# Rows innermost in GpSimd's weight products, scores half a step ahead, value stores behind the key loads

### What does this kernel compute?

```python
for i in range(G):                      # 4 head groups of 32 channels, dilation 2*i + 1
    off = conv1x1(pconv(q_img, pconv_off_w[i]), w_off[i], b_off[i])
    k_list.append(deform_sample(kv[0, :, i], off, mask, dil, dil * PAD))
    v_list.append(deform_sample(kv[1, :, i], off, mask, dil, dil * PAD))
attn = softmax(einsum('bgnc,bgckn->bgnk', qf, ks_))
out = einsum('bgnk,bgckn->bgnc', attn, vs_)     # then w_proj, residual
# layer 1: LayerNorm, causal linear attention, then a routed mix of 8 experts (top 2)
```

### Which lines change?

GpSimd's `weigh` keeps its operands and its result, with the axes of window rows and taps exchanged, so that six rows instead of nine taps are innermost. The input of column weights is then repeated along the innermost axis, and the result is written with a stride of 18 elements there. `distances` moves ahead of unit 0. TensorE computes in one turn of the loop the scores of units 4 to 7 of step `s` in the first four units and those of units 0 to 3 of step `h` in the last four. VectorE follows that order and puts the softmax of `s` between the unit pairs: its first part before pair 0 of `h`, its second behind it, then pair 1. On ScalarE `spread_q` moves from unit 3 to 2, `hats` from 4 to 1, the exponential from 6 to 4. The first 16 value stores (`store_v(0)`) move from before the store of k in stage A to behind the loads of keys and offsets in stage B.

```diff
@@ sync engine
-                store_v(0)
                 sp.wait_ge(dve_a, b * CHAIN_A + CHAIN_A)
                 sp.wait_ge(tap_added, b * SUMS + K_SUMS)
                 sp.dma_start(kd, kwide).then_inc(k_out, 16)
...
                 store_offsets(0)
                 load_offsets(0)
+                store_v(0)
                 store_v(1)
                 sp.wait_ge(v_out, b * V_OUT + V_OUT)
@@ GpSimd
-    view(att[unit % 3][:, TAPS * xp:TAPS * xp + 1], [[KEYS, CHUNKS], [2 * TAPS, WR], [1, TAPS]]),
-    view(hat[v % 3][:, cols + xp:cols + xp + 1], [[2, CHUNKS], [0, WR], [WC, TAPS]]),
-    view(hat[v % 3][:, rows:rows + 1], [[0, CHUNKS], [1, WR], [WR, TAPS]]),
+    view(att[unit % 3][:, TAPS * xp:TAPS * xp + 1], [[KEYS, CHUNKS], [1, TAPS], [2 * TAPS, WR]]),
+    view(hat[v % 3][:, cols + xp:cols + xp + 1], [[2, CHUNKS], [WC, TAPS], [0, WR]]),
+    view(hat[v % 3][:, rows:rows + 1], [[0, CHUNKS], [WR, TAPS], [1, WR]]),
     ALU.mult)
...
 for n in range(UNITS):
+    if h is not None and n == 0:
+        distances(h)
     if v is not None:
         weigh(v, n)
-    if h is not None and n == 2:
-        distances(h)
@@ TensorE, in the unit loop
-                        if s is not None:
-                            for _ in range(TURNS[n]):       # [2, 2, 1, 1, 1, 1, 0, 0]
-                                score(s, m)
-                                m += 1
+                        if n < 4 and s is not None:
+                            score(s, n + 4)
+                        if n >= 4 and h is not None:
+                            score(h, n - 4)
@@ ScalarE
-                        if h is not None and n == 3:
+                        if h is not None and n == 2:
                             spread_q(h)
-                        if h is not None and n == 4:
+                        if h is not None and n == 1:
                             hats(h)
...
-                        if s is not None and n == 6:
+                        if s is not None and n == 4:
                             act.wait_ge(lg_ready, b * STEPS + s + 1)
@@ VectorE, the new order of a step
+                    if s is not None:
+                        pair_of(s, 2)
+                        if o is not None:
+                            offsets_in(o)
+                        pair_of(s, 3)
+                        reduce_columns(s, 3)
...
+                        V.tensor_tensor(lg_of(lg), lg_of(lg), spread(mx), ALU.subtract).then_inc(lg_ready, 1)
+                    if h is not None:
+                        pair_of(h, 0)
+                    if s is not None:
+                        dve.wait_ge(p_ready, b * STEPS + s + 1)
...
+                        V.tensor_tensor(columns, columns, view(lg[:, 0:1], [[1, UNITS * TAPS], [0, WC]]), ALU.mult).then_inc(gx_ready, 1)
+                    if h is not None:
+                        pair_of(h, 1)
```

More of the change, by code:

```diff
@@ L44 @@
 HX, HY = UNITS * TAPS * WC, UNITS * TAPS * WR
-CHAIN_A, CHAIN_B, CHAIN_O, CHAIN_C1, CHAIN_C2, CHAIN_P = 59, 12, 4, 20, 30, 15
+CHAIN_A, CHAIN_B, CHAIN_O, CHAIN_C1, CHAIN_C2, CHAIN_P = 59, 8, 4, 20, 30, 15
 Q_CONV = 41
@@ L202, in hybrid_kernel @@
         mexp, dve_m, qbd_ready = sem("mexp"), sem("dve_m"), sem("qbd_ready")
-        s_mm, s_used = sem("s_mm"), sem("s_used")
+        s_mm, s_used, r_ready = sem("s_mm"), sem("s_used"), sem("r_ready")
         lg_ready, p_ready, gx_ready, a_ready = (sem(n) for n in ("lg_ready", "p_ready", "gx_ready", "a_ready"))
@@ L281, in hybrid_kernel @@
         V_IN = 16 * 12
-        TURNS = [2, 2, 1, 1, 1, 1, 0, 0]
         ALL_UNITS = UNITS * STEPS
@@ L803, in pe_step @@
                 def pe_step(t, v, s, h, o, a):
-                    if t < 0:
-                        return
-                    m = 0
                     for n in range(UNITS):
@@ L819, in pe_step @@
                             attn_turn(a, n - 3)
-                    if s is None:
+                    if t == STEPS:
                         mix(ALL_UNITS - 1)
@@ L1347, in dve_step, with reduce_columns, weighted @@
                         mask_of(0)
[L1348 to L1354, removed]
+                    def reduce_columns(s, pair):
                         dve.wait_ge(s_used, b * ALL_UNITS + UNITS * s + 2 * pair + 2)
-                        reduced.append(ch.did(V.tensor_reduce(
+                        V.tensor_reduce(
                             view(rsum[:, 108 * pair:108 * pair + 1], [[3 * WR, 6], [1, WR], [WR, 3]]),
-                            prod[pair % 2].rearrange("p (n w) -> p n w", w=WC), AX.X, ALU.add)))
-                    def weighted(n):
+                            prod[pair % 2].rearrange("p (n w) -> p n w", w=WC), AX.X, ALU.add).then_inc(r_ready, 1)
+                    def weighted(s, n):
                         if n == 0:
                             dve.wait_ge(hat_ready, b * STEPS + s + 1)
-                        unit, d = UNITS * s + n, DIL[g]
+                        unit, d = UNITS * s + n, DIL[s % G]
                         dve.wait_ge(s_mm, b * ALL_UNITS + unit + 1)
-                        if n >= 4 and n % 2 == 0:
-                            ch.after(reduced[n // 2 - 2])
+                        if n % 2 == 0 and unit >= 4:
+                            dve.wait_ge(r_ready, b * (ALL_UNITS // 2) + unit // 2 - 1)
                         at = TAPS * WC * n
@@ L1372, in weighted, with pair_of @@
                             view(P[unit % 3][:, 0:1], [[WC + 2 * d, 3 * WR], [d, 3], [1, WC]]),
-                            view(weights[:, at:at + 1], [[3 * WC, 3], [0, WR], [1, 3 * WC]]),
+                            view(hat[s % 3][:, at:at + 1], [[3 * WC, 3], [0, WR], [1, 3 * WC]]),
                             ALU.mult).then_inc(s_used, 1)
-                        if n >= 2 and n % 2 == 0:
-                            reduce_columns(n // 2 - 1)
+                    def pair_of(s, pair):
+                        weighted(s, 2 * pair)
+                        if pair:
+                            reduce_columns(s, pair - 1)
+                        weighted(s, 2 * pair + 1)
@@ L1378, in dve_step @@
                     lg_of = lambda a: a.rearrange("p (u n) -> p u n", n=TAPS)
                     spread = lambda a: view(a[:, 0:1], [[1, UNITS], [0, TAPS]])
[L1380 to L1387, removed]
-                            offsets_in(o)
@@ L1389, in dve_step @@
[L1389 to L1402, removed]
@@ L1403, in dve_step @@
-                    columns = weights[:, 0:HX].rearrange("p (n w) -> p n w", w=WC)
-                    V.tensor_tensor(columns, columns, view(lg[:, 0:1], [[1, UNITS * TAPS], [0, WC]]), ALU.mult).then_inc(gx_ready, 1)
-                    ch.close()
+                    if s is not None:
+                        i, ch = s // G, Chain(dve, dve_b, b * STEPS + s, CHAIN_B)
+                        pair_of(s, 2)
+                        if o is not None:
+                            offsets_in(o)
+                        pair_of(s, 3)
+                        reduce_columns(s, 3)
+                        dve.wait_ge(r_ready, b * (ALL_UNITS // 2) + 4 * s + 4)
+                        ch.link(V.tensor_tensor(rsum, rsum, hat[s % 3][:, HX:HX + HY], ALU.mult))
+                        ch.link(V.tensor_reduce(lg, rsum.rearrange("p (n v) -> p n v", v=WR), AX.X, ALU.add))
+                        dve.wait_ge(dve_m, b * (2 * ROUNDS) + 2 * i + 2)
+                        ch.link(V.tensor_tensor(lg, lg, msk[i % 2], ALU.mult))
+                        ch.link(V.tensor_reduce(mx, lg_of(lg), AX.X, ALU.max))
+                        V.tensor_tensor(lg_of(lg), lg_of(lg), spread(mx), ALU.subtract).then_inc(lg_ready, 1)
@@ new lines, in dve_step @@
+                    if h is not None:
+                        pair_of(h, 0)
+                    if s is not None:
+                        dve.wait_ge(p_ready, b * STEPS + s + 1)
+                        ch.link(V.tensor_reduce(tot, lg_of(lg), AX.X, ALU.add))
+                        ch.link(V.reciprocal(inv, tot))
+                        ch.did(V.tensor_tensor(lg, lg, msk[i % 2], ALU.mult))
+                        ch.after(ch.n)
+                        ch.link(V.tensor_tensor(lg_of(lg), lg_of(lg), spread(inv), ALU.mult))
+                        columns = hat[s % 3][:, 0:HX].rearrange("p (n w) -> p n w", w=WC)
+                        V.tensor_tensor(columns, columns, view(lg[:, 0:1], [[1, UNITS * TAPS], [0, WC]]), ALU.mult).then_inc(gx_ready, 1)
+                        ch.close()
@@ L1407, in _ @@
+                    if s is not None and s % 4 == 3 and s + 1 < STEPS:
+                        mask_of(s // 4 + 1)
+                    if h is not None:
+                        pair_of(h, 1)
                 steps(dve_step)
```

### What does the profiler show before the change?

The page is one execution under the profiler, slowest core; times in us unless marked ns, Lnnn a source line. Parts: engine busy times, 40 slices in busy tenths (PEclk is TensorE's granted clock), DMA queues, the critical chain, the costliest instruction groups (busy, mean ns, idle before and its releaser), DMA issues.

```text
span 3995.0 us, 40647 instructions
## 1 busy us (share of the span) xinstructions
PE 2662.7 (67%) x13742; PEld 1979.4 (50%) x13742; DVE 2077.6 (52%) x4119; ACT 1385.1 (35%) x3255; POOL 2085.3 (52%) x1890
## 2 busy tenths in 40 slices
PE   5457778667645777767655577776765457777676
PEld 3246667444224666644422466664442246666443
DVE  6544545365754444536584444453658444454465
ACT  2323434233233333423333333342333233344233
POOL 3736667233464666723355467672336556667133
PEclk8778888788777888878877788887887778888787
DMA  2243332010034333210012433321001343432100
GB/s 69 77 116 98 105 90 87 23 29 17 24 91 115 96 95 93 83 31 24 14 46 77 114 88 100 92 79 30 24 14 46 86 105 91 112 94 62 30 24 16
DMA packets 204858, 270.30 MB, mean 68 GB/s; under 512 B 86729, under 2 KB 154975, under 8 KB 203615
## 3 DMA queue, kind: packets, MB, share of 16 engines
q1 hardware_dynamic: 204638, 267.60, 24.5%
HBM read 209.94 MB, written 57.58 MB: 67 GB/s over the span
## 4 chain that ended last, share of the span: by engine, by line
POOL 31%; PE 28%; issue 12%; DVE 9%; SPq 8%; ACT 6%; DMA 5%; POOLq 0%; PEld 0%; DVEq 0%; PEldq 0%; ACTq 0%
POOL arena L544 16%; POOL arena L517 8%; POOL arena L630 4%; PE P L752 4%; DMA arena<-qd_dram 3%; PE P L786 3%; PE P L736 3%; PE P L700 3%; PE P L767 2%; SPq L404 2%; PE P L843 2%; SPq L400 2%; SPq L343 2%; PE P L848 2%; POOL arena L529 2%
## 5 line engine op out<-in xcount | busy, mean ns | idle before, releaser
L544 POOL TENSOR_TENSOR arena<-arena 128x270 f32<-128x270 f32 x1024 | 1162.8, 1180 | 688.5 <-DVE arena L1404 588.1
L1370 DVE TENSOR_TENSOR arena<-P,arena 128x540 f32<-128x540 f32 x512 | 362.4, 717 | 917.1 <-PE P L767 915.9
L736 PE MATMUL P<-ident,arena 128*108 128x128 f32 x2560 | 418.4, 300 | 481.8 <-POOL arena L544 363.4
L752 PE MATMUL P<-arena 108*128 108x128 f32 x5120 | 733.3, 296 | 0.0
L752 PEld LDWEIGHTS P<-arena 108*128 108x128 f32 x5120 | 691.5, 213 | 0.0
L736 PEld LDWEIGHTS P<-ident,arena 128*108 128x108 f32 x2560 | 320.7, 145 | 625.7 <-POOL arena L544 402.2
L980 ACT ACTIVATE arena<-P 108x512 f32<-108x512 f32 x512 | 303.6, 593 | 889.8 <-PE P L736 887.0
L630 POOL TENSOR_TENSOR arena<-arena 128x128 f32<-128x128 f32 (+1 forms) x512 | 272.5, 543 | 646.3 <-ACT arena L1125 595.4
L767 PE MATMUL P<-arena,qbd 128*128 128x432 f32 (+3 forms) x1024 | 404.2, 505 | 60.7 <-DVE arena L1370 50.8
L517 POOL TENSOR_TENSOR arena<-arena 128x640 f32<-128x640 f32 (+1 forms) x96 | 345.7, 3601 | 120.2 <-ACT arena L960 113.0
L1314 DVE SCALAR_TENSOR_TENSOR arena<-arena,dw_sb 128x1024 f32<-128x1024 f32 (+1 forms) x192 | 344.3, 1872 | 0.0
(11 more groups left out here) (163 smaller groups left out, 3690.0 us busy)
## 6 DMA issues: line engine op xcount, KB each, us to landing
arena<-vd_dram SPq DMA_DIRECT2D x384, 198.0 KB
arena<-vd_dram SPq DMA_DIRECT2D x384, 99.0 KB
arena<-kd_dram SPq DMA_DIRECT2D x64, 181.0 KB, 5.2
kd_dram<-arena SPq DMA_DIRECT2D x4, 2888.0 KB, 8.8
arena<-kd_dram SPq DMA_DIRECT2D x64, 145.0 KB, 4.5
qd_dram<-arena SPq DMA_DIRECT2D x4, 2178.0 KB, 6.7
arena<-qd_dram SPq DMA_DIRECT2D x16, 528.0 KB, 6.9
arena<-qd_dram SPq DMA_DIRECT2D x64, 132.0 KB, 4.9
```

What stands on the lines that cost most here:

```text
L544: ins = nc.gpsimd.tensor_tensor(view(att[unit % 3][:, TAPS * xp:TAPS * xp + 1], [[KEYS, CHUNKS], [2 * TAPS, WR], [1, TAPS]]), view(hat[v % ...
L736: ins = nc.tensor.transpose(P[3 + k // 4][0:KEYS, 128 * (k % 4):128 * (k % 4) + 128], att[unit % 3][:, KEYS * k:KEYS * (k + 1)], ident[:, :])
L752: ins = mm(P[5 + q % 2][:, 128 * (n % 4):128 * (n % 4) + 128], keysT[unit % 2][0:KEYS, 128 * k:128 * k + 128], view(vt[v % 2][0:KEYS, at:a ...
L1370: V.tensor_tensor(prod[n // 2 % 2][:, 540 * (n % 2):540 * (n % 2) + 540], view(P[unit % 3][:, 0:1], [[WC + 2 * d, 3 * WR], [d, 3], [1, WC] ...
```

### How fast was the old version?

| what | before |
|---|---|
| median of 3 runs | 3999.22 us (3997.32 to 4000.44) |
| profiled execution, its own time | 3996.92 us |
| its span in the trace | 3995.0 us |
| busy: PE, DVE, ACT, POOL | 67%, 52%, 35%, 52% |
| PE weight loads (overlap PE) | 50% |
| mean granted TensorE clock | 0.809 |
| chain that ended last | POOL 31%, PE 28%, issue 12%, DVE 9%, SP queue 8% |
| first product of L544 in five successive steps of stage B, starts | 475.2, 500.0, 532.9, 559.2, 598.4 us |
| value loads in the last of these steps, issued | 565.0 to 575.0 us |
| L1370 on DVE, 512 times | 362.4 us busy, 917.1 us idle before it |

### What was expected?

The prediction took TensorE to set the ordinary steps of stage B and late q each fourth; a round of 22 + 28 + 22 + 35 = 107 us saves 16, times 16 rounds 260 us, giving 3735 us, 8 in 10 between 3620 and 3860.

### Did it help?

The edit saved 7.2% of the run time.

| what | before | changed |
|---|---|---|
| median | 3998.27 us | 3708.89 us (3703.20 to 3711.89) |
| ratio | | 0.9276, interval 0.9260 to 0.9292 |
| profiled span | 3995.0 us | 3710.1 us |
| busy: PE, DVE, ACT, POOL | 67%, 52%, 35%, 52% | 69%, 57%, 38%, 43% |
| mean granted TensorE clock | 0.809 | 0.832 |

What follows compares the result with a forecast made beforehand.

Steps and rivals of the forecast that it cites:

- The main cause: Stage B: with the softmax under TensorE's second half of a step, most of GpSimd's 588 us idle for it goes.
- even at the old duration it would just fit: Stage B steps: GpSimd's 21 us a step with old products would still fit; new products make it 14 us.
- Duration of the product: GpSimd's 270-element product in stage B: 0.7 to 0.8 us in place of 1180 ns, from the operand repeated along its innermost axis.
- the forecast's way to a slower kernel: GpSimd's product: the 18-element write stride slows it to, say, 2.0 us, step at least 34, kernel about 4200; slower overall 0.08.
- 22 + 28 + 22 + 35 = 107: One round of four stage B steps: 107 us in place of 123, saving 16 us, times 16 rounds.
- The ordinary steps: Stage B steps set by TensorE: 19 us, rising to some 22 with slow clock after waits.
- the q step: Each fourth step of stage B: ScalarE gets q 19 us late, then five units follow, about 35 us.
- The step with offsets and output turns: Stage B step where offsets and output turns come in: TensorE sets it, 28 us.
- gain and loss cancel: Value stores: 10.9 us off the chain at stage A's end, but ahead of stage B's value loads, so no net change.
- the forecast's 260: Stage B's total saving: 16 us a round times 16 rounds, 260 us.

### Why was the prediction right, and which terms were off?

3735 us was forecast, 3709 measured, 289 us less than before. The changed kernel was not measured again beside the later runs, and the kernel before moved by 6 to 9 us between them, so the differences below carry about as much.

**The main cause, as forecast in kind: the softmax no longer stands between two runs of GpSimd's products, and the products are shorter.** Before, GpSimd idled 588 us for the softmax, in the changed kernel 344, and its share of the chain that ended last fell from 31% to 14%. The parts, each measured: the new order with the old products took 3857 us against 3992.5 (136 us, of which the moved stores give 24); the new products in the old order 3923 (70 us). The two add up to 206 us, and 289 were measured: the new products are worth 70 us in the old order and 148 in the new one.

**Step that failed: "even at the old duration it would just fit".** The forecast weighed GpSimd's 21 us of work a step against TensorE's 22 and found the old products nearly free. With the new order and the old products the kernel took 3857 us, 148 more than with the new ones. GpSimd's throughput was the smaller part of it at most: the new order puts VectorE's softmax at a time at which GpSimd multiplies, and VectorE's operations with two SBUF inputs were held until GpSimd's products had ended (the row-weight operation 1933 ns on average and over 4 us at most, against 611 on average before). With the three such operations of the softmax's first part replaced by one-input reductions of equal length (a kernel that computes something else), and the old products kept, the kernel took 3747 us. So 110 of the 148 us were this hold. The other 38 are not GpSimd's duration alone, as two-input operations further back in the softmax were then longer by 0.5 us a step. The Trainium skill states the rule ("SBUF — State Buffer", "SBUF: two separate sides"): VectorE and GpSimd share a pair of ports under an exclusive lock, taken by a VectorE operation with two SBUF inputs against a GpSimd operation that reads SBUF; whichever starts first has it for its whole instruction. This case agrees on which operations wait, and shows more than one instruction's wait: 3.5 us, three products of 1.1 us.

**Duration of the product: 0.7 to 0.8 us forecast, 0.696 measured, but for a wrong reason, so by luck.** The forecast took the input repeated along the innermost axis for the cause. With that input read at stride 1 the product took 757 ns, at stride 10 it took 910, and with strides of 10 and 6 on the two inputs, as before, 1180. The wide read strides cost, not the missing repeat: 153 ns for the first, while the last 270 ns may also come from the order of the axes. The forecast came out since the operation it was drawn from, the distances, also reads without wide strides. The Trainium skill has a rule on it ("GPSIMD Engine Reference", "Performance pitfalls for Q7 kernels"): reads whose step exceeds 8 bytes pay about half more an element. The direction agrees; here one wide input (40 bytes) made the whole instruction 20% longer than with strides of 1, and the old form 56%. The write with a stride of 18 elements, the forecast's way to a slower kernel, did not hurt: plain additions on GpSimd, drawn out to 270 elements, give 751 ns, and the product with this write and plain reads took 757.

**A round: 22 + 28 + 22 + 35 = 107 us forecast, 21.1 + 33.7 + 20.3 + 34.0 = 109.1 measured.** The ordinary steps and the q step were right within 0.9 to 1.7 us: TensorE sets the first, busy for 18.5 of 21.1 and 18.9 of 20.3 us, at the full clock, where the forecast had allowed for a slow one; and in the other q still comes 19 us after its start. The step with offsets and output turns was mis-sized by 5.7 us: the forecast added TensorE's products and left out that VectorE, in order, waits there 10.6 us for the offsets with the softmax behind it. With that handling moved to the end of VectorE's step the kernel took 3626 us, 83 less; this step and the one behind it then took 48.3 us in place of 55.2, where the forecast had 28 + 22 = 50.

**Stores: "gain and loss cancel" was wrong by 24 us.** The forecast put the loads of stage B ahead by the stores' own 10.9 us; they went ahead by 17.5 (193.5 to 176.0). The store of k behind the value stores was delayed too, and its landing, 8.8 us, was on the chain; with the stores alone put back the kernel took 3733 us, 24 more.

**The sum was in part luck.** The round's 5.7 us too little in one step and 3.6 too much in the other three partly cancel. Measured over a middle round the saving is 15.0 us, not 16, or 240 us for sixteen in place of the forecast's 260; the stores give 24. The remaining 25 us lie outside the middle rounds, which the forecast took for all sixteen: from the last key load of the first image to the first q load of the second, which holds the last steps of stage B, stage C and stage A, it took 542.2 us even with the stores put back, against 572.4 before. What shrank there is not split further.

### What carries over to other kernels?

When work is moved so that two engines overlap, compare not only their busy time with the step, but what each runs at the same moment: VectorE operations with two SBUF inputs beside GpSimd work that reads SBUF are held, and a duration that grows in such lines alone gives it away (here a median of 609 ns became 1496). Give GpSimd's inputs unit or zero stride along the innermost axis and put the wide stride on the write (here 1180 ns became 696). In an in-order engine every wait for something new goes behind the work that others are waiting for: one call moved to the end of a step gave 83 us here.

### What did the runs show of the hardware?

- In the run with the new order and the old products a VectorE multiplication of 432 elements with both inputs in SBUF took 607 ns at the least and 4240 at the most, and one of 4.09 us lasted through three of GpSimd's back-to-back products. Its mean grew with the product's: 648, 689, 849 and 1933 ns beside products of 696, 757, 910 and 1182 ns. Operations with an input in PSUM (715 ns) or with one input (603 ns) were not touched.
- GpSimd's product of 270 elements took 696 ns with input strides of 0 and 1, 757 with 1 and 1, 910 with 10 and 1, 1180 with 10 and 6, the last with a write along taps, the others with a write stride of 18.
